# Full-height matmuls without a reader in the second layer's attention of a two-layer transformer kernel

## The chip, the cores and the metric

The kernel runs on one Trainium2 chip, on all 8 of its cores (two dies, cores 0 to 3 and 4 to 7). The metric is the device time in microseconds (us) of the slowest core. Each core computes its own share and no core waits for another, so the time is that of the core that happens to be last.

## The reference

Two layers over x of shape (2, 1024, 512). In each, the input is normalised, and x gets the sum of an attention and a feed-forward part of the same normalised input:

```python
xn = _layernorm(x, axis=-1)
x = x + _L0_attn_ref(xn, ...) + _L0_ffn_ref(xn, ...)
xn = _layernorm(x, axis=-1)
x = x + _L1_attn_ref(xn, ...) + _L1_ffn_ref(xn, ...)
```

Layer 0 has 32 query heads of width 16 on one key and value head, and a gated feed-forward of width 1376. Layer 1 is what the change touches:

```python
scores = jnp.einsum('bqhd,bkhd->bhqk', xq, xk) / math.sqrt(HEAD_DIM)   # 32 heads on 8 key heads, rotary
scores = jnp.where(causal[None, None], scores, -jnp.inf)
probs = jax.nn.softmax(scores.astype(jnp.float32), axis=-1)
out = jnp.einsum('bhqk,bkhd->bqhd', probs, xv).reshape(b, s, N_HEADS * HEAD_DIM)
return out @ Wo
```

and its feed-forward part is a linear layer (`x @ W_base.T + b_base`) plus a rank-16 correction from the two best of eight experts.

## The kernel before, in words

Four cores share a batch of 1024 tokens. In layer 0 each core works on its whole batch. In layer 1 it computes keys and values for all 1024 tokens and queries, attention and output for the 256 tokens that it owns. Each engine has its own program, written out in order; semaphores tie them together. TensorE does what its program says in that order, and an instruction that waits holds up all behind it.

Layer 1's attention takes the eight key heads in four pairs (`PAIRS`), the two heads of a pair in the upper and the lower 64 partitions of the same tiles. The matmuls of one head (`row` items and scores) are therefore 64 partitions high (`tile_position=(r, 0)`, r 0 or 64). It has three kinds of work:

- **Items** (`item1`, TensorE L1585, VectorE L1243). A `row` item computes for one head and one query tile t all scores against 128 (t + 1) keys (L1601), and VectorE reduces them to their maximum under the mask (L1259). There are 16 per pair. A `turn` item transposes a pair's maxima (TensorE L1594); VectorE splits them into two parts (L1099, L1101), and four DMAs of the SP queue (L661) put them into the query operand's extra rows, so that the scores come out with the maximum already taken off. 68 items in all: 64 rows and 4 turns. Row items with t below 4 are small and use PSUM bank 4 alone; the large ones use banks 5 and 6, and among the first eight every second one banks 2 and 3 (`item_at1`). An item waits until VectorE has read the item before it in the same bank (`item1_done`).
- **Scores** (`scores1`, L1605). 96 tiles, 24 per pair: a matmul of 64 partitions (L1618) and on the diagonal a small one that adds the mask (L1621). ScalarE takes the exponential (L1001). Four banks go round, so tile `at` waits for the exponential of tile `at - 4`. The first tile of a pair also waits for the DMAs of the pair's maxima (`m_in1`), and tile 2 for the sum into `own` (`own_done`, VectorE L1281).
- **Values** (`values1`, L1625): for each pair and key tile 8 matmuls that sum into bank 7 (L1636). At the end of a pair ScalarE copies the bank (L994). From there the softmax sums go by DMA to a table, are inverted on VectorE (L1267), spread on TensorE (`sums1`, L1651) and multiplied in (L1272), and then the output projection follows (`output1`, L1660).

The order on TensorE is plain code. The first 23 items (`AHEAD1`) are issued ahead of the scores, behind the last two matmuls of the linear layer (`base`, L1504): 11 after the seventh and 12 after the eighth. Then come two transposes (L1679) and two matmuls (L1682) of the rank-16 part, and then the loop over the 96 score tiles, in which the other 45 items are spread over the first 64 tiles (`items1_behind`, `SPREAD1`). The projections that go before (`project1`, L1523 to L1534) use banks 2 and 7; ScalarE copies them out and counts `pj_done`.

## Time and profile before

| what | us |
|---|---|
| median of three runs | 813.83 (807.87 to 813.89) |
| the profiled execution | 821.44 |
| its span, on core 5, the slowest | 819.6 |
| span of its quickest core, 7 | 798.7 |
| TensorE busy on core 5 | 762.9 (93%) |
| VectorE, ScalarE busy on core 5 | 511.3, 408.4 |

The span runs from the first to the last instruction of a core; the profiled execution's time is 1.8 us longer. The profile gives the TensorE clock as a share of the full 2.4 GHz that was granted; 0.50 is the 1.2 GHz level. Matmuls are pipelined, so a TensorE that shows busy is not one at its peak. In the chain of waits, each step is followed back to what released it.

### The profile page before, as it was taken

The numbers are of one execution on the slowest core, as the hardware profiler recorded it, in microseconds if no ns is written. First come the engines' busy times: TensorE is split into PE (matmuls) and PEld (weight loads), VectorE is DVE, ScalarE is ACT, GpSimd is POOL, SyncE is SP. The second block draws the span as 40 slices with busy tenths as digits, with TensorE's granted clock in tenths as the row PEclk, the third lists the DMA queues.
The fourth block names the chain that finished last, engine by engine and source line by source line (L and its number), as shares of the span: only waits on it lengthen the run. The fifth ranks groups of instructions, "written<-read, shape, count | busy, mean of one in ns | idle before, by whom it ended". The sixth has DMA issues, their size and how long they took to land.

```text
span 819.6 us, 10986 instructions; the slowest of 8 cores (798.7 to 819.6 us)
## 1 busy us (share of the span) xinstructions
PE 762.9 (93%) x4162; PEld 429.1 (52%) x4162; DVE 511.3 (62%) x673; ACT 408.4 (50%) x775; POOL 142.2 (17%) x119
## 2 busy tenths in 40 slices
PE   3999999999999999999999999999998989888895
PEld 2778777767777534333333334444433465535542
DVE  5422365465456688888888887756865027867631
ACT  3442212212221388777777777755767632126551
POOL 2253333223435302000000100100001011120000
PEclk9888888889999999999999999999999979869897
DMA  8469644555432250000000000000000041730000
GB/s 223 123 165 197 133 112 108 119 125 130 104 78 52 56 156 8 8 9 8 8 9 8 8 9 8 8 2 9 7 8 3 7 134 53 160 59 9 9 9 34
DMA packets 52340, 50.78 MB, mean 62 GB/s; under 512 B 9760, under 2 KB 36960, under 8 KB 52288
## 3 DMA queue, kind: packets, MB, share of 16 engines
q1 hardware_dynamic: 52160, 50.01, 24.9%
q8 instruction: 33, 0.54, 0.3%
q14 instruction: 19, 0.16, 0.1%
q10 hardware_dynamic: 128, 0.07, 0.0%
HBM read 39.47 MB, written 6.95 MB: 57 GB/s over the span
## 4 chain that ended last, share of the span: by engine, by line
PE 85%; ACT 5%; DVE 4%; issue 3%; DMA 1%; SPq 1%; POOL 0%; ACTq 0%; DVEq 0%
PE ps L1547 15%; PE ps L1476 14%; PE ps L1407 12%; PE ps L1301 11%; PE ps L1302 10%; PE ps L1303 10%; ACT buffer L951 3%; PE ps L1636 2%; PE ps L1618 2%; PE ps L1601 2%; PE ps L1363 1%; PE ps L1660 1%; PE ps L1523 1%; DVE buffer L1110 1%; PE ps L1312 1%
## 5 line engine op out<-in xcount | busy, mean ns | idle before, releaser
L1110 DVE TENSOR_REDUCE buffer<-ps 128x1 f32<-128x1024 f32 x256 | 303.3, 1219 | 93.2 <-PE ps L1407 92.2
L951 ACT ACTIVATE buffer<-ps 128x512 f32<-128x512 f32 x512 | 268.5, 601 | 107.6 <-PE ps L1476 107.5
L1476 PE MATMUL ps<-buffer 64*128 64x512 f32 x512 | 168.3, 470 | 10.5 <-ACT buffer L951 10.3
L1407 PE MATMUL ps<-buffer 64*128 64x512 f32 x512 | 163.2, 426 | 2.4 <-DVE buffer L1110 2.4
L724 POOL TENSOR_TENSOR buffer<-buffer 128x512 fp32r<-128x512 f32 (+5 forms) x58 | 103.1, 1793 | 314.5 <-ACT buffer L835 140.3
L1476 PEld LDWEIGHTS ps<-buffer 64*128 64x128 f32 x512 | 67.8, 184 | 158.6 <-ACT buffer L951 138.4
L1301 PE MATMUL ps<-buffer 128*128 128x512 f32 (+2 forms) x336 | 144.0, 429 | 3.0 <-POOL buffer L724 1.5
L1302 PE MATMUL ps<-buffer 128*128 128x512 f32 (+2 forms) x336 | 139.0, 414 | 0.0
L1303 PE MATMUL ps<-buffer 128*128 128x512 f32 (+2 forms) x336 | 138.6, 412 | 0.0
L1547 PE MATMUL ps<-buffer 128*17 128x512 f32 x1024 | 135.6, 601 | 1.0 <-ACT buffer L951 0.7
L1407 PEld LDWEIGHTS ps<-buffer 64*128 64x128 f32 x512 | 83.1, 187 | 30.5 <-issue 12.9
L1301 PEld LDWEIGHTS ps<-buffer 128*128 128x128 f32 (+2 forms) x336 | 67.0, 199 | 32.8 <-issue 14.5
L1303 PEld LDWEIGHTS ps<-buffer 128*128 128x128 f32 (+2 forms) x336 | 67.3, 200 | 15.8
L1302 PEld LDWEIGHTS ps<-buffer 128*128 128x128 f32 (+2 forms) x336 | 67.4, 200 | 13.3
L896 ACT ACTIVATE buffer<-ps 128x512 f32<-128x512 f32 (+1 forms) x22 | 13.1, 597 | 117.4 <-PE ps L1303 117.4
L1259 DVE CUSTOM_DVE_ANT_0 buffer<-ps,buffer 128x640 f32<-128x640 f32 (+3 forms) x64 | 46.2, 755 | 17.4 <-PE ps L1601 17.0
L1001 ACT ACTIVATE buffer<-ps 128x512 f32<-128x512 f32 (+3 forms) x96 | 40.9, 498 | 28.9 <-PE ps L1621 26.1
L1146 DVE TENSOR_TENSOR buffer<-buffer,ps 128x512 f32<-128x512 f32 (+1 forms) x22 | 15.1, 688 | 59.2 <-PE ps L1303 59.2
L835 ACT ACTIVATE buffer<-buffer 128x1024 fp32r<-128x1024 f32 (+1 forms) x22 | 22.9, 1040 | 55.3 <-DMA buffer<-in_wgu 55.3
L1601 PE MATMUL ps<-buffer 64*128 64x512 f32 (+3 forms) x96 | 33.7, 456 | 6.4 <-DVE buffer L1259 5.0
L1547 PEld LDWEIGHTS ps<-buffer 128*17 128x17 f32 x1024 | 17.1, 95 | 39.3 <-ACT buffer L951 20.2
L1618 PE MATMUL ps<-buffer 64*128 64x512 f32 (+3 forms) x96 | 28.1, 443 | 2.2 <-DMA buffer<-buffer 1.8
(128 smaller groups left out, 480.9 us busy)
## 6 DMA issues: line engine op xcount, KB each, us to landing
buffer<-in_wgu SPq DMA_DIRECT2D x40, 256.0 KB, 5.2
buffer<-qparts SPq DMA_DIRECT2D x72, 128.0 KB, 5.6
buffer<-in_wdn SPq DMA_DIRECT2D x20, 256.0 KB, 2.8
qparts<-buffer SPq DMA_DIRECT2D x16, 256.0 KB
buffer<-in_x SPq DMA_DIRECT2D x8, 256.0 KB, 5.3
buffer<-buffer SPq DMA_DIRECT2D x64, 32.0 KB
buffer<-kparts SPq DMA_DIRECT2D x12, 128.0 KB, 4.0
buffer<-buffer SPq DMA_DIRECT2D x80, 4.0 KB
```

Source lines behind the costliest of these rows:

```text
L724: pool.tensor_tensor(raw_lo, raw, hi.bitcast(F32), ALU.subtract).then_inc(done, 1)
L951: act.activation(prob[at % P_RING], bank(at % S_RING), ACT.Exp, scale=SCALE).then_inc(p_ready, 1)
L1110: dve.tensor_reduce(maxes[b % 2][:, h * TPC + a:h * TPC + a + 1], src, AX_X, ALU.max).then_inc(item_done, 1)
L1259: dve.tensor_tensor_reduce(out=masked[j % 2][:, 0:w], in0=src[:, 0:w], in1=q_mask2[:, N - w:N], scale=1.0, scalar=LOWEST, op0=ALU.add, op1 ...
L1301: pe.matmul(dst, hi_w, hi_x, start=start, stop=False)
L1302: pe.matmul(dst, hi_w, lo_x, start=False, stop=False)
L1303: return pe.matmul(dst, lo_w, hi_x, start=False, stop=stop)
L1407: last = pe.matmul(dst[:, k0:k0 + CH], q_slot[n][r:r + HALF, c, h % 2, a * P:(a + 1) * P].bitcast(F32R), k_max[r:r + HALF, k0:k0 + CH].bit ...
L1476: pe.matmul(bank(at % S_RING), k_slot[r:r + HALF, kt * P:(kt + 1) * P].bitcast(F32R), q_slot[n][r:r + HALF, c, h % 2, :].bitcast(F32R), st ...
L1547: mm = pe.matmul(bank(7)[32 * h:32 * h + DH + 1, :], v0[:, kt, :], prob[(HG * quad + h) % P_RING], start=(kt == 0), stop=(kt == TT - 1), t ...
L1601: last = pe.matmul(dst[:, k0:k1], q_slot1[p][r:r + HALF, t * P:(t + 1) * P].bitcast(F32R), k_slot1[p][r:r + HALF, k0:k1].bitcast(F32R), st ...
L1618: last = pe.matmul(dst[:, a:CH], k_slot1[p][r:r + HALF, kt * P:(kt + 1) * P].bitcast(F32R), q_slot1[p][r:r + HALF, cols].bitcast(F32R), st ...
```

## The change

A helper `keep_clock` issues `n` matmuls of 128 partitions, 128 columns of weights and 512 moving columns, from the constant table `sel` read as bf16, into a bank that is begun anew by the next matmul there. It is called at three places: twice after each of the 23 items ahead of the loop (into bank 7), once ahead of each `row` item's own matmuls after those (into the item's own bank, behind the wait for that bank; 42 rows), and once in each of the score tiles 81 to 90 (into bank 4). That makes 46 + 42 + 10 = 98 calls of `pe.matmul`. A fourth call, with `n` = 0, does nothing. A wait for all projections' copies (`pj_done`) is also put ahead of the seventh matmul of the linear layer, since bank 7 was the projections'.

```diff
+IDLE_AHEAD, IDLE_GAP, IDLE_ROW = 2, 0, 1
+IDLE_LAST = range(81, 91)
...
+            def keep_clock(dst, n):
+
+                table = sel[:, :, :].rearrange("p a q -> p (a q)").bitcast(BF16)
+                for _ in range(n):
+                    pe.matmul(dst, table[:, 0:P], table[:, 0:CH], start=True, stop=True)
...
                     r = HALF * e
+                    if j >= AHEAD1:
+                        keep_clock(dst[:, 0:CH], IDLE_ROW)
                     for k0 in range(0, P * (t + 1), CH):
...
             for i in range(BASE_EARLY, BASE_NEXT):
                 base(i)
+            pe.wait_ge(pj_done, len(PJ))
             ahead = 0
             for i in range(BASE_NEXT, OT * KC):
                 base(i)
                 while ahead < AHEAD1 * (i + 1 - BASE_NEXT) // (OT * KC - BASE_NEXT):
                     item1(ahead)
+                    keep_clock(bank(7), IDLE_AHEAD)
                     ahead += 1
...
+            keep_clock(bank(7), IDLE_GAP)
             for at in range(len(TILES1)):
...
                     output1(OUT1_AT[at])
+                if at in IDLE_LAST:
+                    keep_clock(bank(4), 1)
                 for p, kt in steps1_behind(at):
                     values1(p, kt)
```

On TensorE, at the first items ahead of the loop, the program before reads (L1504 `base`, L1601 `row` items; in brackets what an instruction waits for):

```order
L1504 MATMUL ps<-buffer 128x512 x5
L1601 MATMUL ps<-buffer 128x512 [waits q_sorted]
L1601 MATMUL ps<-buffer 128x128
L1601 MATMUL ps<-buffer 128x128 [waits q_sorted]
L1601 MATMUL ps<-buffer 128x512 [waits pj_done]
L1601 MATMUL ps<-buffer 128x128
L1601 MATMUL ps<-buffer 128x128 [waits item1_done]
```

and now (L1512 `base`, L1611 `row` items, L1507 the new matmuls):

```order
L1512 MATMUL ps<-buffer 128x512 x4
L1512 MATMUL ps<-buffer 128x512 [waits pj_done]
L1611 MATMUL ps<-buffer 128x512 [waits q_sorted]
L1611 MATMUL ps<-buffer 128x128
L1507 MATMUL ps<-buffer 128x512 x2
L1611 MATMUL ps<-buffer 128x128 [waits q_sorted]
L1507 MATMUL ps<-buffer 128x512 x2
L1611 MATMUL ps<-buffer 128x512 [waits pj_done]
L1611 MATMUL ps<-buffer 128x128
L1507 MATMUL ps<-buffer 128x512 x2
L1611 MATMUL ps<-buffer 128x128 [waits item1_done]
```

Each item is followed by two of the new matmuls, and the first of these that bank 7 takes stands behind the moved wait.

On TensorE in the loop over score tiles, at its start, before (L1618 and L1621 scores, L1601 items):

```order
L1618 MATMUL ps<-buffer 128x512 [waits mask2,tables1,m_in1_0]
L1621 MATMUL ps<-buffer 128x128
L1618 MATMUL ps<-buffer 128x512
L1621 MATMUL ps<-buffer 128x128
L1601 MATMUL ps<-buffer 128x512 [waits item1_done]
L1601 MATMUL ps<-buffer 128x256
L1618 MATMUL ps<-buffer 128x512 [waits own_done]
L1601 MATMUL ps<-buffer 128x256 [waits item1_done]
```

and now (L1628 and L1631 scores, L1611 items, L1507 the new matmuls):

```order
L1628 MATMUL ps<-buffer 128x512 [waits mask2,tables1,m_in1_0]
L1631 MATMUL ps<-buffer 128x128
L1628 MATMUL ps<-buffer 128x512
L1631 MATMUL ps<-buffer 128x128
L1507 MATMUL ps<-buffer 128x512 [waits item1_done]
L1611 MATMUL ps<-buffer 128x512
L1611 MATMUL ps<-buffer 128x256
L1628 MATMUL ps<-buffer 128x512 [waits own_done]
L1507 MATMUL ps<-buffer 128x512 [waits item1_done]
L1611 MATMUL ps<-buffer 128x256
```

The wait for the bank now stands on the new matmul, and the item's own matmuls come behind it; scores and values keep their places.

## Rows read from the trace of the kernel before

**Rows 1.** Spans of cores and the mean granted clock of TensorE.

```profile
core 1: 812.1 us, clock 0.959
core 3: 817.4 us, clock 0.937
core 5: 819.6 us, clock 0.931
```

**Rows 2.** Stretches of core 5: busy time of each engine, granted clock, DMA share, GB/s.

```profile
710.00:720.00 10.00, 9.17 (x21) 4.86 (x22) 8.09 (x26) 0.00 (x0) 2.44 (x4) 0.59 0.96 172
720.00:730.00 10.00, 7.54 (x18) 3.93 (x17) 7.17 (x22) 0.56 (x2) 1.73 (x2) 0.50 0.04 11
730.00:740.00 10.00, 9.06 (x61) 4.29 (x63) 6.95 (x15) 5.36 (x12) 4.59 (x4) 0.88 0.39 70
770.00:780.00 10.00, 9.59 (x62) 4.75 (x58) 5.81 (x13) 6.15 (x15) 0.00 (x0) 0.66 0.05 14
```

**Rows 3.** Timeline of core 5, items ahead of the loop: start, us, instruction, idle before.

```profile
718.86 0.56 DVE L1259 CUSTOM_DVE_ANT_0 buffer<-ps,buffer 128x384 f32<-128x384 f32 x1 [1.51 <-PE ps L1601]
...
725.36 2.74 SPq L661 DMA_DIRECT2D buffer<-buffer  x4
...
727.50 0.96 DVE L1259 CUSTOM_DVE_ANT_0 buffer<-ps,buffer 128x768 f32<-128x768 f32 x1 [0.89 <-PE ps L1601]
...
728.56 3.62 PE L1682 MATMUL ps<-buffer 128*128 128x512 f32 x4
...
732.11 0.59 PE L1618 MATMUL ps<-buffer 64*128 64x512 f32 x2
```

**Rows 4.** Chain of waits of core 5: start, us, what.

```profile
654.81 0.23 PE ps L1302
...
704.03 0.61 ACT buffer L924
...
724.70 0.84 PE ps L1601 x2
...
747.70 1.78 DMA buffer<-buffer
```

**Rows 5.** Timeline of core 6: the second, third and fourth turn.

```profile
728.44 0.28 PE L1594 MATMUL ps<-buffer 128*16 128x128 f32 x1 [0.22 <-DVE buffer L1259]
...
746.20 0.28 PE L1594 MATMUL ps<-buffer 128*16 128x128 f32 x1 [0.22 <-DVE buffer L1259]
...
762.57 0.27 PE L1594 MATMUL ps<-buffer 128*16 128x128 f32 x1 [1.79 <-DVE buffer L1259]
```

**Rows 6.** Stretch of core 6 from its second to its fourth turn.

```profile
728.40:762.60 34.20, 28.77 (x362) 16.45 (x362) 23.72 (x64) 20.92 (x50) 0.00 (x0) 1.00 0.04 11
```

**Rows 7.** Timeline of core 2: the second and third turn.

```profile
733.91 0.30 PE L1594 MATMUL ps<-buffer 128*16 128x128 f32 x1 [0.19 <-DVE buffer L1259]
...
752.95 0.30 PE L1594 MATMUL ps<-buffer 128*16 128x128 f32 x1 [0.19 <-DVE buffer L1259]
```

**Rows 8.** Stretch of core 2 between these two turns.

```profile
733.90:753.00 19.10, 17.59 (x194) 9.99 (x194) 12.55 (x34) 10.75 (x27) 0.00 (x0) 0.81 0.04 10
```

**Rows 9.** Timeline of core 5: the third and fourth turn.

```profile
762.53 0.28 PE L1594 MATMUL ps<-buffer 128*16 128x128 f32 x1 [0.22 <-DVE buffer L1259]
...
781.27 0.27 PE L1594 MATMUL ps<-buffer 128*16 128x128 f32 x1 [1.66 <-DVE buffer L1259]
```

**Rows 10.** All 96 score matmuls, first to last start; core 1, core 3, core 5.

```profile
L1618 PE MATMUL ps<-buffer x96: 217/471/792, 716.8 to 794.2; 64*128 64x512 f32 x48, 64*128 64x384 f32 x16, 64*128 64x256 f32 x16, 64*128 64x128 f32 x16
...
L1618 PE MATMUL ps<-buffer x96: 232/527/793, 715.9 to 799.0; 64*128 64x512 f32 x48, 64*128 64x384 f32 x16, 64*128 64x256 f32 x16, 64*128 64x128 f32 x16
...
L1618 PE MATMUL ps<-buffer x96: 217/441/792, 732.1 to 801.8; 64*128 64x512 f32 x48, 64*128 64x384 f32 x16, 64*128 64x256 f32 x16, 64*128 64x128 f32 x16
```

**Rows 11.** Stretch of core 3 in the loop.

```profile
760.00:770.00 10.00, 9.79 (x103) 5.29 (x100) 6.92 (x18) 6.54 (x15) 0.00 (x0) 0.81 0.05 14
```

**Rows 12.** Stretch of core 1 late in the loop.

```profile
770.00:780.00 10.00, 10.00 (x103) 6.15 (x95) 1.79 (x3) 3.77 (x10) 0.00 (x0) 0.50 0.01 3
```

## The prediction

> **What bounds the kernel now.** I read the cores' spans first. The time is that of the last core, and the cores run the same program: the quickest needs 798.7 us, core 1 812.1, core 3 817.4, core 5 819.6, and their mean granted clocks are 0.959, 0.937 and 0.931 [rows 1]. So what makes a core last is largely its TensorE clock. Next I read the stretches of the last part, where the change stands. On core 5 the clock is at its lower level, 1.2 GHz, from about 712 to 732 us (0.59, 0.50 and 0.88 of full in three stretches of 10 us), and again for some 7 us around 773 (0.66) [rows 2]. TensorE is not idle there (9.17 and 7.54 of 10 us busy), but what it does ahead of the fall are short matmuls of 64 partitions with waits between them.
>
> The part has two pieces. Ahead of the loop, VectorE is the engine that works and TensorE the one that is waited for at times: VectorE stood idle 1.51 and 0.89 us for an item's matmuls [rows 3]. In the loop the coupling of the engines can be read from the time between two turns, 17 items apart, the same work on every core. At full clock that is 17.76 us and for the last, shorter step 16.37 [rows 5], with TensorE busy 28.77 of 34.2 us [rows 6]. On core 2 the clock was 0.81 [rows 8] and the same 17 items took 19.04 [rows 7], 1.28 more; had TensorE alone set the pace, 17.76 / 0.81 would have been 21.9, or 4.2 more. So a lengthening of TensorE's work by a quarter comes through to about 0.31. On core 5 the last step took 18.74 instead of 16.37 [rows 9]: 2.4 us lost to 6.8 us at half clock ((1 - 0.66) / 0.5 x 10). Work of 4.4 us took 6.8, so a doubling of TensorE's work comes through to 0.54.
>
> From that the loop at full clock: core 5's 96 score tiles took 69.7 us from first to last start [rows 10], less 2.4 is 67.3. Core 1 took 77.4 and core 3 took 83.1.
>
> **The change part by part.** *The price of one new matmul.* 512 columns at full height follow each other at 0.23 us at full clock and two 64-partition ones took 0.84 at half, so 0.42 each [rows 4]. The weights' load is taken as covered by the matmul before it; if it isn't, 0.33.
>
> *Ahead of the loop (46 matmuls).* If the clock stays up, 23 x 2 x 0.23 = 10.6 us are added to TensorE. Per large and small item VectorE needs some 1.6 us (0.96 + 0.56 for the two sizes seen, and reads of the result), and TensorE 1152 columns on average plus four new matmuls, 0.5 + 0.9 = 1.4, so they fit in VectorE's shade, barely. What falls away is the two longest waits of VectorE, 1.51 + 0.89, and half of the 3.62 us of the rank-16 matmuls: 4.2 in all. But the first scores also wait for the first maxima, and their DMAs are issued from 725.36 on, 2.74 us for four, and land 1.78 after [rows 3, 4]. They can start earlier only by VectorE's wait ahead of the turn, 1.5 us: 723.9 + 2.74 + 1.78 = 728.4 instead of the 732.11 at which the scores begin. That leaves 3.7 us. From below the gain is nothing (the items stay bound by VectorE and the DMAs), from above 4.2. I take 3.7.
>
> *The moved wait* costs nothing: ScalarE's last copy ends at 704.6 [rows 4], and four matmuls of the linear layer still stand ahead of the wait.
>
> *In the loop (42 + 10 matmuls).* 52 x 0.23 = 12.0 us of TensorE's work. In a stretch of 34.2 us TensorE had 5.4 us without work [rows 6], and about 33 rows' worth of 0.23, 7.6 us, is to go in; so part must show. Each of the 42 stands behind the wait for its bank and ahead of the item's own matmuls, thus on the way from TensorE to VectorE; queued behind it are the item, the next scores and values, for which VectorE and ScalarE wait. Late in the loop there is no idle time at all (10.00 of 10 us on core 1, at half clock [rows 12]). By the share of 0.31 the 52 cost 3.7 us, by 0.54 they cost 6.5; I take 5. The ends are 0, all in the gaps, and 52 x 0.33 = 17, all on the path with their loads. A gain below 0 is not to be had from the work itself; what the clock gives is counted apart.
>
> *What the clock gives in the loop.* If it stays up throughout, core 5 gets 2.4 us back, core 1 gets 77.4 - 67.3 = 10.1. Core 3 was at 0.81 for part of the loop [rows 11]; if it stays there, it would need 67.3 x 19.04 / 17.76 = 72.1, so it gets 11.0; its new matmuls are dearer, 52 x 0.28 x 0.54 = 8, and its gain ahead of the loop some 3. The end behind the loop stays as it is.
>
> A rule that speaks against the change: there is a third state beside the two levels, 0.81, on cores 2 and 3 [rows 8, 11], while core 6 had full clock [rows 6]. The Trainium skill ("TensorE: Matmul & The Clock Gate", section "Seeing it yourself") has a peak-current limiter that takes a whole die to 13/16 of its clock once three of its cores run dense matmuls, and says that operands of all zeros or ones don't trip it. More work on TensorE on all cores would then bring on just this state; but the table `sel` holds only zeros and ones, which read as bf16 are zeros and ones too, so by the same rule the added matmuls are the harmless kind.
>
> **The sum.** For core 5 of the profiled execution: 821.4 - 3.7 - 2.4 + 5 = 820.3. For core 1, whose span and the 1.8 us around it make 813.9, which is the median of the runs shown: 813.9 - 3.7 - 10.1 + 5 = 805.1. For core 3: 819.2 - 3 - 11 + 8 = 813.2. The profiled execution is 0.9% above the median because core 5 reached the loop late (first score 732.1 us, against 716.8 on core 1 [rows 10]), which has nothing to do with this part. In a common run the last core will be of the kinds of 1 and 3, so I take the middle, **809 us**, 0.6% faster than 813.83. The forecast's own range is 803 to 814. About 1% is what a measurement of this kernel can tell from no change.
>
> **The rivals.**
>
> *The new matmuls disappear in TensorE's gaps.* For it: VectorE and ScalarE are busy 23.7 and 20.9 of 34.2 us in the loop and TensorE waits for both of them. Against it: at 0.81 the same work did take longer. Then the 5 us fall away: 804. Chance 0.20.
>
> *The new matmuls are all on the path* (the one that ends slower). Place: each of the 42 behind its bank's wait and each of the 10 in a stretch without idle time. Price 12 to 17 us instead of 5. Against the gains of 3.7 and, mean of cores 1 and 3, 10.5, the change breaks even at 14.2, that is at 0.27 us for each of the 52. With the loads on the path, 17: 813.8 - 14.2 + 17 = 816.6. For it: the full array is taken, so the two heads' matmuls of 64 partitions can't stand beside it. Against: the shares of 0.31 and 0.54. Chance 0.12.
>
> *The lower clock state spreads.* More cores fall to 0.81 in this part. By core 2, the loop then takes 72.1 instead of 67.3, and the new matmuls 8 instead of 5: 809 + 4.8 + 3 = 816.8 on a core that had neither before. For it: two cores are there without the change. Against: core 6 and core 5 keep full clock with TensorE almost as busy. It is this that the limiter of the Trainium skill's page above would do. Chance 0.12.
>
> *The clock falls as before.* The change doesn't do what it is written for: the lower level comes at 712 us and stays. Then each pair of items takes TensorE 1.0 + 1.7 = 2.7 us instead of VectorE's 1.6, so 11.5 x 1.1 = 12.7 are lost ahead of the loop, and the loop's 5 too: 831. For it: before, the level stayed low for 20 us with TensorE busy most of the time. Against: that level ended just when the rank-16 matmuls, full height and without gaps, had run (728.56 to 732.1 [rows 2, 3]), and the new ones are of full height and without gaps. Chance 0.06.
>
> **How the numbers follow.** The forecast gets the remaining 0.50. Faster by over 1% is below 805.7: 0.17 of the second case's and 0.15 of the forecast's chance, 0.32. Slower by over 1% is above 822: the last case, and some 0.09 from the two before it and from runs in which a core comes late as core 5 did: 0.15. That leaves 0.53. The range of 800 to 820 holds the forecast, the gaps' case and most of the two that end near 817; the ends of the loop's cost, 0 and 17 us, are 804 and 821.
>
> **What would show it.** Right: in the stretches from the first item to the end of the loop the granted clock stands at 1.00 (or 0.81) and not at 0.50 on all cores; the first score comes some 24 us after ScalarE's last copy of a projection instead of 28 (704.0 to 732.1 [rows 3, 4]); the time between two turns on a core at full clock goes from 17.76 to about 19.5; TensorE's idle time there shrinks from 5.4 in 34.2 us to nearly none; cores 1 and 3 of before come closer to the others. Wrong: half clock in the part in spite of the change, a turn-to-turn time at 17.8 or below (the gaps hold all of it) or above 21 (they hold nothing), or 0.81 on cores that had full clock.

## The result, and the profile after

In the same comparison the changed kernel took 843.81 us (median of four runs, 842.96 to 846.22) against 813.86 before: a ratio of 1.0397 with an interval of 1.0335 to 1.046. The ratio is taken from undisturbed runs alone, without the one of 891.46 us that the four before hold. The kernel is slower by 4%; 809 had been predicted, within 800 to 820. The profiled execution took 844.33 us.

The cores of that execution, with their mean granted clock, four of the eight:

```profile
core 0: 822.1 us, clock 0.989
core 5: 820.5 us, clock 0.987
core 6: 840.0 us, clock 0.948
core 7: 842.0 us, clock 0.943
```

Cores 0 to 5 all lie between 819.8 and 823.6. Beside [rows 1] the mean clock of cores 1, 3 and 5 has risen (core 5 from 0.931 to 0.987, cores 1 and 3 to 0.987 and 0.989), and their time hasn't fallen: 821.8, 822.1 and 820.5. There are two things to explain: six cores with the clock at full in this part, none of which is below 819.8, where before the quickest needed 798.7; and two cores that need 20 us more.

The stretches of core 0: all from the first item to the first score, then the loop over the score tiles in two pieces (start and end, length, busy time of TensorE's matmuls PE and weight loads PEld, of VectorE, ScalarE and GpSimd with the number of instructions, granted clock, DMA share, GB/s):

```profile
690.70:717.00 26.30, 25.03 (x89) 9.19 (x88) 18.23 (x52) 0.56 (x2) 5.24 (x5) 1.00 0.47 96
717.00:776.60 59.60, 57.58 (x500) 28.48 (x499) 32.47 (x86) 29.12 (x65) 4.58 (x4) 1.00 0.06 12
776.60:804.40 27.80, 26.52 (x262) 13.77 (x261) 6.16 (x12) 14.79 (x33) 0.00 (x0) 1.00 0.03 7
```

The clock stands at 1.00 in all three; the 0.50 of [rows 2] is gone. But TensorE now has no idle time to speak of: 84.1 us busy of 87.4 in the loop, where core 6 before was busy 28.8 of 34.2 [rows 6]. The same program on core 7, ahead of its first item and in the same two pieces of the part:

```profile
660.00:670.00 10.00, 9.06 (x34) 5.62 (x33) 7.69 (x24) 4.00 (x8) 3.18 (x10) 0.81 0.11 28
...
692.70:722.10 29.40, 28.94 (x91) 10.24 (x90) 17.59 (x51) 0.55 (x2) 4.15 (x4) 0.81 0.42 77
722.10:822.20 100.10, 97.56 (x761) 47.15 (x760) 38.63 (x97) 44.34 (x97) 4.57 (x4) 0.80 0.04 8
```

The loop takes 100.1 us there against 87.4 on core 0. The 0.81 began at 655.1, 38 us before the first new matmul is issued (693.24). The 0.80 of the loop is a mean: 92.5 us at 0.81, 6.1 at half clock (from 799.0 on) and 1.5 at full.

Where in the loop the time went is read from ScalarE's exponentials, one for each score tile. The timeline of core 0, ScalarE, at the 1st, 65th, 81st and 95th of them (start, duration of the group, instruction, idle time before):

```profile
717.63 2.59 ACT L1003 ACTIVATE buffer<-ps 128x512 f32<-128x512 f32 x5 [1.94 <-PE ps L1631]
...
779.92 2.79 ACT L1003 ACTIVATE buffer<-ps 128x512 f32<-128x512 f32 x7 [2.20 <-PE ps L1631]
...
790.87 0.38 ACT L1003 ACTIVATE buffer<-ps 128x256 f32<-128x256 f32 x1 [0.19 <-PE ps L1631]
...
804.84 0.45 ACT L1003 ACTIVATE buffer<-ps 128x128 f32<-128x128 f32 x2 [0.24 <-PE ps L1631]
```

and of core 6 before, which had full clock in the first piece (all but 0.3 us) and in the last:

```profile
716.51 3.81 ACT L1001 ACTIVATE buffer<-ps 128x512 f32<-128x512 f32 x8 [3.80 <-PE ps L1621]
...
764.21 1.85 ACT L1001 ACTIVATE buffer<-ps 128x512 f32<-128x512 f32 x4 [2.52 <-PE ps L1621]
...
779.41 0.38 ACT L1001 ACTIVATE buffer<-ps 128x256 f32<-128x256 f32 x1 [0.18 <-PE ps L1621]
...
787.82 0.45 ACT L1001 ACTIVATE buffer<-ps 128x128 f32<-128x128 f32 x2 [0.23 <-PE ps L1621]
```

Three pieces come out of each. The **first 64 tiles**, where the 42 items with a new matmul stand: 779.92 - 717.63 = 62.3 us against 47.7, so 14.6 more, 0.35 for each new matmul. The **middle** (65th to 81st, no new matmuls): 10.95, the time at full clock, against 15.2 on core 6, whose clock fell there. The **late tiles** (81st to 95th, ten new matmuls): 14.0 against 8.4, so 5.6 more, 0.56 for each. Together 20.2 us for 52 new matmuls, 0.39 each.

The turn to turn time of [rows 5], on core 0:

```profile
733.38 0.28 PE L1602 MATMUL ps<-buffer 128*16 128x128 f32 x1 [0.20 <-DVE buffer L1261]
...
756.92 0.28 PE L1602 MATMUL ps<-buffer 128*16 128x128 f32 x1 [0.20 <-DVE buffer L1261]
```

23.54 us instead of 17.76, with 16 rows in between, 0.36 for each: beyond the 21 at which the prediction called itself wrong. And the piece ahead of the loop, core 0, a large and a small item with their new matmuls (L1611 items, L1507 new, L1261 VectorE's maxima):

```profile
695.19 0.61 PE L1611 MATMUL ps<-buffer 64*128 64x512 f32 x2
695.73 0.61 PE L1507 MATMUL ps<-buffer 128*128 128x512 bf16 x2
695.84 0.96 DVE L1261 CUSTOM_DVE_ANT_0 buffer<-ps,buffer 128x768 f32<-128x768 f32 x1 [0.78 <-PE ps L1611]
696.27 0.38 PE L1611 MATMUL ps<-buffer 64*128 64x256 f32 x1
696.58 0.60 PE L1507 MATMUL ps<-buffer 128*128 128x512 bf16 x2
697.12 0.61 PE L1611 MATMUL ps<-buffer 64*128 64x512 f32 x2
```

From large item to large item 1.93 us (starts: 0.54 for the large, 0.54 for two new ones, 0.31 for the small, 0.54 for two more), where 1.4 had been reckoned against 1.6 of VectorE. VectorE waits 0.78 us for the item: TensorE has become the bound there.

The late tiles show most plainly what happens. Core 0, tiles of two heads with the new matmul between them (L1628 and L1631 scores):

```profile
799.32 0.50 PE L1628 MATMUL ps<-buffer 64*128 64x512 f32 x1
799.66 0.23 PE L1631 MATMUL ps<-buffer 64*128 64x128 bf16 x1
799.81 0.10 PEld L1507 LDWEIGHTS ps<-buffer 128*128 128x128 bf16 x1
799.82 0.39 PE L1507 MATMUL ps<-buffer 128*128 128x512 bf16 x1
800.13 0.18 PEld L1628 LDWEIGHTS ps<-buffer 64*128 64x128 f32 x1 [0.23 <-issue]
800.14 0.50 PE L1628 MATMUL ps<-buffer 64*128 64x512 f32 x1
```

and the same kind of place on core 6 before:

```profile
784.33 0.50 PE L1618 MATMUL ps<-buffer 64*128 64x512 f32 x2
784.67 0.23 PE L1621 MATMUL ps<-buffer 64*128 64x128 bf16 x2
784.67 0.20 PEld L1618 LDWEIGHTS ps<-buffer 64*128 64x128 f32 x2
784.71 0.42 PE L1618 MATMUL ps<-buffer 64*128 64x384 f32 x2
```

Before, the two heads' tiles, in the upper and the lower 64 partitions, ran side by side (x2): 0.38 us from one pair of tiles to the next. Now each tile stands alone, and from tile to tile it takes 0.82.

The loads of the weights (PEld) show more. Before, the load for the next pair of tiles begins at 784.67, together with the mask's matmuls. Now the new matmul's load begins 0.16 us after the mask's matmul, and the next tile's load 0.32 us after that, close to the 0.10 of the new one's load and the 0.23 of its columns. On core 0 this distance is 0.32 at all 52 new matmuls of the loop (0.321 to 0.323), 16.7 us in all, where 20.2 were lost. By these times neither the new matmul's load nor the one behind it is covered by the matmul ahead.

### The profile page after: what moved, and what is told of

It is laid out like the page before. It is cut to its first block, busy times and chain, and to the rows that moved or that the text cites. A ratio compares the mean times of both kernels' runs of the same rounds, so it can differ in the third digit from the quotient of the medians.

```text
span 842.0 us, 11182 instructions; the slowest of 8 cores (819.8 to 842.0 us)
## 1 busy us (share of the span) xinstructions
PE 795.5 (94%) x4260; PEld 429.8 (51%) x4260; DVE 513.0 (61%) x673; ACT 410.8 (49%) x775; POOL 143.8 (17%) x119
## 4 chain that ended last, share of the span: by engine, by line
PE 86%; ACT 5%; DVE 4%; issue 2%; SPq 2%; DMA 2%; POOL 0%; ACTq 0%; DVEq 0%
PE ps L1555 15%; PE ps L1478 13%; PE ps L1409 11%; PE ps L1303 9%; PE ps L1304 8%; PE ps L1305 8%; PE ps L1507 4%; PE ps L1611 4%; ACT buffer L953 3%; PE ps L1646 3%; PE ps L1628 2%; PE ps L1670 2%; PE ps L1531 1%; PE ps L1365 1%; PE ps L1537 1%
## 5 line engine op out<-in xcount | busy, mean ns | idle before, releaser
L1112 DVE TENSOR_REDUCE buffer<-ps 128x1 f32<-128x1024 f32 x256 | 303.4, 1220 | 85.0 <-PE ps L1409 84.1
L726 POOL TENSOR_TENSOR buffer<-buffer 128x512 fp32r<-128x512 f32 (+5 forms) x58 | 104.9, 1826 | 293.6 <-ACT buffer L837 119.2
L1303 PE MATMUL ps<-buffer 128*128 128x512 f32 (+2 forms) x336 | 136.7, 407 | 3.8 <-DVE buffer L1066 1.8
L1304 PE MATMUL ps<-buffer 128*128 128x512 f32 (+2 forms) x336 | 131.8, 392 | 0.0
L1305 PE MATMUL ps<-buffer 128*128 128x512 f32 (+2 forms) x336 | 131.1, 390 | 0.0
L1303 PEld LDWEIGHTS ps<-buffer 128*128 128x128 f32 (+2 forms) x336 | 62.0, 184 | 33.1 <-issue 13.5
L1261 DVE CUSTOM_DVE_ANT_0 buffer<-ps,buffer 128x640 f32<-128x640 f32 (+3 forms) x64 | 47.5, 757 | 41.9 <-PE ps L1611 41.5
L1305 PEld LDWEIGHTS ps<-buffer 128*128 128x128 f32 (+2 forms) x336 | 62.1, 185 | 15.1
L1003 ACT ACTIVATE buffer<-ps 128x512 f32<-128x512 f32 (+3 forms) x96 | 43.3, 494 | 52.2 <-PE ps L1631 47.0
L1304 PEld LDWEIGHTS ps<-buffer 128*128 128x128 f32 (+2 forms) x336 | 62.1, 185 | 12.4
L1507 PE MATMUL ps<-buffer 128*128 128x512 bf16 x98 | 38.7, 436 | 1.0 <-DVE buffer L1261 0.7
L1628 PE MATMUL ps<-buffer 64*128 64x512 f32 (+3 forms) x96 | 37.4, 474 | 0.0
L1555 PEld LDWEIGHTS ps<-buffer 128*17 128x17 f32 x1024 | 17.1, 95 | 39.3 <-ACT buffer L953 20.3
```

The source lines that it names most:

```text
L726: pool.tensor_tensor(raw_lo, raw, hi.bitcast(F32), ALU.subtract).then_inc(done, 1)
L1112: dve.tensor_reduce(maxes[b % 2][:, h * TPC + a:h * TPC + a + 1], src, AX_X, ALU.max).then_inc(item_done, 1)
L1261: dve.tensor_tensor_reduce(out=masked[j % 2][:, 0:w], in0=src[:, 0:w], in1=q_mask2[:, N - w:N], scale=1.0, scalar=LOWEST, op0=ALU.add, op1 ...
L1303: pe.matmul(dst, hi_w, hi_x, start=start, stop=False)
L1304: pe.matmul(dst, hi_w, lo_x, start=False, stop=False)
L1305: return pe.matmul(dst, lo_w, hi_x, start=False, stop=stop)
```

## The experiments

The theory (S in the expectations): a new matmul costs more than its columns, because it is 128 partitions high among matmuls that are 64 high; each **change of height** costs time of its own (the loads of the weights are laid bare) and keeps the two heads from running side by side. The main rival: it costs its **columns**, on a TensorE without slack, whatever its height and place. Others: the second matmul at a place, or all of them, go into gaps; the moved wait or the matmuls ahead of the loop cost the time; the clock.

All are measured by the same pieces as above, on cores whose clock was full there, since which cores stand at 0.81 differs from run to run (none to six of the eight). Figures for "ahead" are from the first item to the first score.

**Without the 42 in the loop** (e2_no_row):

```diff
-IDLE_AHEAD, IDLE_GAP, IDLE_ROW = 2, 0, 1
+IDLE_AHEAD, IDLE_GAP, IDLE_ROW = 2, 0, 0
```

> Takes out the 42 new matmuls in the loop's items, keeps the 46 ahead of the loop and the 10 late in it. In the changed kernel the first 64 score tiles take 62.3 us on cores at full clock, against 47.7 to 50.2 before. Theory S (a full-height matmul among the 64-partition ones costs more than its columns, since nothing stands beside it and the weights' load is laid bare): the 64 tiles fall by 42 x 0.35 = 14.6 us, to 47.7 to 50, the upper end where the half clock comes back for some us. Rival C (the matmuls cost just their 512 columns, 0.22 us, and the rest of the loss is from elsewhere, the matmuls ahead of the loop or late in it): they fall by 9 us, to 53.

Measured: ScalarE's exponentials on core 1, 1st and 65th:

```profile
718.27 3.81 ACT L1003 ACTIVATE buffer<-ps 128x512 f32<-128x512 f32 x8 [1.94 <-PE ps L1631]
...
767.34 2.80 ACT L1003 ACTIVATE buffer<-ps 128x512 f32<-128x512 f32 x7 [2.45 <-PE ps L1631]
```

49.1 us for the first 64 tiles, with 3.4 us at half clock among them; the late tiles, unchanged, 14.0. So the 42 are worth 13.2 to 14.6 us, not the 9.7 of their columns (42 x 0.23). On core 2 the clock fell ahead of the loop in spite of its 46 new matmuls (17.1 us at half, 34.1 us ahead instead of 26.4). The whole took 833.3.

**Without the 46 ahead of the loop** (e3_no_ahead):

```diff
-IDLE_AHEAD, IDLE_GAP, IDLE_ROW = 2, 0, 1
+IDLE_AHEAD, IDLE_GAP, IDLE_ROW = 0, 0, 1
```

> Takes out the 46 new matmuls ahead of the loop, keeps the other 52. First item to first score takes 26.4 us in the changed kernel at full clock, and 23.7 before with half clock for some 20 us of it. Theory S: back to some 23.7 with half clock for about 20 us again; the first 64 tiles stay at 62 to 64. Rival (the moved wait costs the 2.7 us): it stays at 26 us, with the half clock in it. Rival H (the clock holds for another reason than the new matmuls): below 21 us at full clock.

Measured: ahead 23.7 us on core 5, with some 20 of them at half clock, as before, though the moved wait is still there: the wait costs nothing. The first 64 tiles took 63.1 on core 4 (2.0 of them at half clock), the late ones 14.0: both costs in the loop are independent of the piece ahead. With the 46 the clock stood at full, and the piece was still 2.6 us longer (26.3 against 23.7). The whole took 843.5, with six cores at 0.81.

**Shorter new matmuls, 128 columns instead of 512** (e4_short):

```diff
-                    pe.matmul(dst, table[:, 0:P], table[:, 0:CH], start=True, stop=True)
+                    pe.matmul(dst[:, 0:P], table[:, 0:P], table[:, 0:P], start=True, stop=True)
```

> All 98 new matmuls stay where they are, with 128 moving columns instead of 512, so 0.16 us fewer each at full clock. Rival C (they cost their columns): the loss goes to a quarter: the 64 tiles 62.3 - 0.75 x 14.6 = 51.4 us, tiles 80 to 95 14.1 - 0.75 x 5.5 = 10.0. Theory S (0.16 us of the 0.35 and of the 0.55 is columns): the 64 tiles 62.3 - 42 x 0.16 = 55.6, tiles 80 to 95 12.5. Both if the clock still holds; if it falls to half, the columns are what holds it.

Measured on core 3, ahead of the loop, for the loop's greater part and for the late tiles:

```profile
689.00:718.00 29.00, 27.51 (x90) 12.59 (x89) 17.85 (x52) 0.56 (x2) 5.34 (x6) 0.59 0.48 94
718.00:793.00 75.00, 72.20 (x516) 37.12 (x516) 35.19 (x92) 30.47 (x66) 4.43 (x4) 0.66 0.02 6
811.60:824.00 12.40, 12.40 (x109) 6.79 (x109) 1.36 (x2) 6.53 (x14) 0.00 (x0) 1.00 0.01 1
```

and the 81st and 95th exponential:

```profile
811.62 0.38 ACT L1003 ACTIVATE buffer<-ps 128x256 f32<-128x256 f32 x1 [0.19 <-PE ps L1631]
...
824.02 0.45 ACT L1003 ACTIVATE buffer<-ps 128x128 f32<-128x128 f32 x2 [0.23 <-PE ps L1631]
```

The clock is at its lower level for most of the first two (0.59 and 0.66), so the first 64 tiles give no price. But in the late tiles it stands at 1.00, and there the theories part: they took 12.4 us (core 2 the same), where S had 12.5 and the columns alone would have given 10.0. With a quarter of the columns a late matmul still costs 0.40 us instead of 0.56; the 0.16 saved is the columns. As many matmuls with 512 columns had left the clock at 1.00 on core 0; with 128 it fell. The whole took 860.0.

**Two new matmuls at every second late tile** instead of one at each (e5_pairs):

```diff
-                if at in IDLE_LAST:
-                    keep_clock(bank(4), 1)
+                if at in IDLE_LAST and at % 2:
+                    keep_clock(bank(4), 2)
```

> The 10 late matmuls stay 10, but stand two behind each second head's scores instead of one behind each tile, so that none is between the two heads of a tile. Tiles 80 to 95 take 14.1 us in the changed kernel, 8.6 before. Theory S (part of the price is that the two heads' matmuls of 64 partitions no longer run side by side, and each change of height lays a load bare): 5 x (0.43 + 0.2) = 3.2, so 11.8 us. Rival C (position doesn't matter): stays at 14.1.

Measured, 81st and 95th exponential on core 2:

```profile
787.49 0.38 ACT L1003 ACTIVATE buffer<-ps 128x256 f32<-128x256 f32 x1 [0.19 <-PE ps L1631]
...
798.86 0.45 ACT L1003 ACTIVATE buffer<-ps 128x128 f32<-128x128 f32 x2 [0.24 <-PE ps L1631]
```

11.4 us instead of 14.0, with the same ten matmuls of the same 512 columns; the first 64 tiles stayed at 62.3. Half the changes of height, about half the cost (3.0 instead of 5.6 above 8.4). The columns can't explain that. The edit does two things at once, since it also lets the two heads' tiles run side by side again; it doesn't part the one from the other.

**A second new matmul at each of the 42 places**, and none late (e7_row2):

```diff
-IDLE_AHEAD, IDLE_GAP, IDLE_ROW = 2, 0, 1
-IDLE_LAST = range(81, 91)
+IDLE_AHEAD, IDLE_GAP, IDLE_ROW = 2, 0, 2
+IDLE_LAST = range(0)
```

> Two new matmuls ahead of each of the 42 row items in the loop instead of one; none late in the loop, those ahead of the loop as in the changed kernel. There, with one, the first 64 score tiles take 62.3 us at full clock, and about 47.7 without. Theory S (the first one pays for the change of height, a load laid bare and the gap in the item's chain; a second one right behind it pays for its 512 columns alone, 0.22): 62.3 + 42 x 0.22 = 71.5 us. Rival P (each costs 0.35, whatever stands beside it): 62.3 + 14.6 = 77. Rival G (TensorE has gaps left that hold some): below 70. Tiles 80 to 95 go back to 8.6 us at full clock in all of them.

Measured: 69.9 us for the first 64 tiles on core 4 (exponentials at 714.13 and 784.01), 8.4 for the late ones. The second matmul at a place adds 7.6 us, 0.18 each, where the first added 0.35. Its load begins 0.015 us after the first one's at all 42 places, so it is covered. That is somewhat below the price of its columns, and at the edge of what the gaps would give (below 70); that it adds as much as the first, 77, is out.

**The 42 at half height**, in the half of the array in which the item's own matmuls run (e8_half; none late):

```diff
-            def keep_clock(dst, n):
+            def keep_clock(dst, n, rows=slice(0, P), at=0):
...
-                    pe.matmul(dst, table[:, 0:P], table[:, 0:CH], start=True, stop=True)
+                    pe.matmul(dst, table[rows, 0:P], table[rows, 0:CH], start=True, stop=True, tile_position=(at, 0))
...
-                        keep_clock(dst[:, 0:CH], IDLE_ROW)
+                        keep_clock(dst[:, 0:CH], IDLE_ROW, slice(r, r + HALF), r)
```

> The 42 matmuls ahead of the row items stay and keep their 512 columns, but are 64 partitions high, in the same half of the array as the item behind them; the late 10 are out, those ahead of the loop stay. Theory S (the height makes them dear: a full-height one empties the array, and the other head's scores can't run beside it): the 64 tiles fall from 62.3 to about 47.7 + 42 x 0.22 = 57, if the clock holds. Rival Q (the place in the item's chain makes them dear, the height doesn't matter): they stay at 62. If the clock falls to half for more than a few us, the height is what holds it, and the time says nothing of the price.

Measured on core 0, the stretch of the loop:

```profile
717.00:789.00 72.00, 65.22 (x751) 37.53 (x749) 39.19 (x98) 42.06 (x97) 4.58 (x4) 1.00 0.07 16
```

and the timeline: the 1st exponential, a place with a new matmul on TensorE, the 65th exponential:

```profile
718.55 3.94 ACT L1003 ACTIVATE buffer<-ps 128x512 f32<-128x512 f32 x8 [1.94 <-PE ps L1631]
...
736.35 0.50 PE L1628 MATMUL ps<-buffer 64*128 64x512 f32 x1 [0.31 <-DMA buffer<-buffer]
736.36 0.39 PE L1507 MATMUL ps<-buffer 64*128 64x512 bf16 x1
736.40 0.46 PE L1611 MATMUL ps<-buffer 64*128 64x256 f32 x1
...
770.14 2.80 ACT L1003 ACTIVATE buffer<-ps 128x512 f32<-128x512 f32 x7 [2.45 <-PE ps L1631]
```

51.6 us for the first 64 tiles: the same 512 columns now cost 0.093 us each instead of 0.35. The new matmul starts 0.01 us after the other head's scores and runs beside them. TensorE has idle time again (busy 65.2 of 72.0). The clock stays at 1.00 through the loop on cores 0 and 1; on cores 2 to 5 it was at half for 3.4 to 6.8 us of it. This is cheaper than the theory had it (57). The whole took 827.5 (median of three): in the profiled execution cores 6 and 7 stood at 0.81, with 17.1 us at half clock, and needed 84.4 us for a loop that took 71.2 on core 0.

**Full height behind full height** (e12_values: e8 and 18 more, 128 high, each right behind a step of values, whose matmuls are 128 high):

```diff
                     for k0 in range(0, P * (t + 1), CH):
...
+                    if at < SPREAD1 and steps1_behind(at - 1):
+                        keep_clock(scores_bank1(at), 1)
```

> As the kernel with 64-partition matmuls ahead of the loop's row items (first 64 tiles 51.6 us at full clock there), with 18 full-height ones of 512 columns more, each right behind a step of value matmuls, which are 128 partitions high, and ahead of the next scores, in the bank that these write next. Theory S (what is dear is the change of height and the heads kept from running side by side, neither of which these add): 18 x 0.22 = 4 us, so 55.6. Rival F (a full-height matmul of 512 columns costs 0.35 wherever it stands): 18 x 0.35 = 6.3, so 57.9.

Measured: 56.2 us for the first 64 tiles on core 2 (exponentials at 715.88 and 772.08), 4.6 more than with the half-height ones alone, 0.26 for each of the 18. Where the height has to change at that place anyway, a full-height matmul costs near its columns: nearer to the theory (55.6) than to the 0.35 of a full-height one among items (57.9).

**The change of height alone** (e13_switch: e8 and, ahead of each of the 42, one matmul 128 high with 32 columns):

```diff
                     if j >= AHEAD1:
+                        table = sel[:, :, :].rearrange("p a q -> p (a q)").bitcast(BF16)
+                        pe.matmul(dst[:, 0:32], table[:, 0:P], table[:, 0:32], start=True, stop=True)
                         keep_clock(dst[:, 0:CH], IDLE_ROW, slice(r, r + HALF), r)
```

> As the kernel with 64-partition matmuls ahead of the loop's row items (first 64 tiles 51.6 us at full clock), and ahead of each of these 42 one more, of full height and only 32 moving columns (0.013 us of columns). It adds the change of height and takes next to no columns. Theory S, in the form that the array must run empty at each change of height and the loads can't be hidden: 0.17 to 0.26 us each as in the full-height one of 512 columns (0.35) less its columns (0.18 to 0.22 as the second of two cost) or less the 0.09 of the low one: 51.6 + 42 x 0.13 to 0.26 = 57 to 62.5. Rival N (it is the 512 columns over which the other head stands still, not the change): 42 x 0.03 = 1.3, so 53.

Measured: the timeline of core 1, between the 1st and the 65th exponential a place with new matmuls (L1633 the scores' mask, L1609 the 32 columns, L1507 the half-height one):

```profile
714.52 2.45 ACT L1003 ACTIVATE buffer<-ps 128x512 f32<-128x512 f32 x5 [1.94 <-PE ps L1633]
...
730.06 0.23 PE L1633 MATMUL ps<-buffer 64*128 64x128 bf16 x1
730.22 0.19 PE L1609 MATMUL ps<-buffer 128*128 128x32 bf16 x1
730.34 0.39 PE L1507 MATMUL ps<-buffer 64*128 64x512 bf16 x1
...
774.95 1.85 ACT L1003 ACTIVATE buffer<-ps 128x512 f32<-128x512 f32 x4 [3.07 <-PE ps L1633]
```

60.4 us instead of 51.6: 8.8 us for 42 matmuls that have a sixteenth of the columns, 0.01 us, each. That is 0.21 us for a change to full height and back, the small matmul's own load among it; at full clock slightly less, as 1.9 us of the piece were at half clock (core 2, with 1.2, took 60.1: 0.20). The timeline shows the two halves of it: 0.16 us from the mask to the small matmul and 0.12 from there to the next. Less the columns (by the 0.23 for 512 of the prediction 0.06 and 0.01) 0.10 and 0.11 are left. The kernel as a whole (868.8 us, median of three) says nothing on this, since four other cores fell to the lower clock level for 17 to 89 us of the loop.

Four more runs looked for a version that keeps the clock for less.

**One instead of two behind each item, none in the loop** (e6_ahead1):

```diff
-IDLE_AHEAD, IDLE_GAP, IDLE_ROW = 2, 0, 1
-IDLE_LAST = range(81, 91)
+IDLE_AHEAD, IDLE_GAP, IDLE_ROW = 1, 0, 0
+IDLE_LAST = range(0)
```

> One new matmul behind each of the 23 items ahead of the loop instead of two, and none in the loop. Theory S: with one, TensorE's share per pair of items falls by 2 x 0.22 us and VectorE hardly waits, so first item to first score takes 26.4 - 11 x 0.44 = 21.5 us at full clock, against 23.7 before and 26.4 with two; the loop goes back to 69.6 to 78 us with falls to half clock in it. As a whole 2 us faster than before on a core at full clock. Rival (the clock falls with one matmul per item): half clock ahead of the loop for some 17 us and 27 us or more.

Missed. The piece ahead on core 4, and a little beyond on both sides:

```profile
687.00:722.00 35.00, 32.66 (x66) 12.48 (x67) 19.26 (x55) 0.55 (x2) 6.29 (x6) 0.56 0.39 83
```

The clock fell here: 30.7 us at half on cores 0 and 4 and 32.9 on core 1, and the piece took 34.5 to 35.4 us; on cores 5 to 7 26.9 with 10.2 at half. One new matmul behind each item is worse than none: the clock fell, and the work was done at the lower level with the new matmuls added to it. The six runs took 825.3 to 844.8, those of the kernel before in the same comparison 820.6 to 887.9; that is too wide for a ratio, and no gain can be read from it.

**One behind each item, and four at the start of pairs two to four** (e9_gap), ahead of the wait for the pair's maxima:

```diff
+                if at and at % PAIR_TILES == 0:
+                    pe.wait_ge(p1_ready, at - S_RING1 + 1)
+                    keep_clock(scores_bank1(at), IDLE_GAP)
```

(with `IDLE_AHEAD, IDLE_GAP, IDLE_ROW = 1, 4, 0` and none late)

> As the kernel with one new matmul behind each item ahead of the loop, and four more at the start of each of the pairs 2 to 4, ahead of the first scores' wait for the DMAs of the maxima, in the bank that these scores write next; no others in the loop. Theory S: there TensorE waits 1 to 2 us for the DMAs anyway and all that is ahead has been done, so 12 matmuls cost nothing, and where they hold the clock, the loop takes 67 to 68 us on cores at full clock instead of 69.6 to 78; 4 to 8 us faster than before as a whole. Rival (the falls of the clock in the loop come from other stretches too): the loop keeps falls and takes 69 to 75.

Inconclusive: six cores stood at 0.81. On core 3, which did not, the piece ahead took 34.3 us with 30.7 at half, and the clock fell in the loop all the same (14.1 us for the middle instead of 10.95, 6.8 at half); on core 2 it was at half for 34.1 us of the loop. That is what the rival had (falls from other stretches too). The median was 844.86, again with no ratio.

**All of them at half height** (e10_half_all), two for each of the 22 rows among the first 23 items, in the item's own half and bank and ahead of its matmuls, one in the loop, none late:

```diff
-                    if j >= AHEAD1:
-                        keep_clock(dst[:, 0:CH], IDLE_ROW)
+                    keep_clock(dst[:, 0:CH], IDLE_ROW if j >= AHEAD1 else IDLE_AHEAD, slice(r, r + HALF), r)
...
-                    keep_clock(bank(7), IDLE_AHEAD)
```

> All new matmuls 64 partitions high, in the item's own half and bank and ahead of its own matmuls: two for each of the first 23 items, one for each row item in the loop, none late. Theory S: ahead of the loop the change of height is gone, two matmuls of 512 columns per item stay, 0.43 us in the item's chain: first item to first score 23 to 25 us if the clock holds, the loop 71 as in the kernel with 64-partition ones in the loop. Rival (height is what holds the clock ahead of the loop): half clock there for 17 us or more, and 33 us from first item to first score.

Measured: ahead of the loop the clock fell. Core 0, from 700 to 710:

```profile
700.00:710.00 10.00, 10.00 (x29) 4.64 (x28) 4.82 (x13) 0.00 (x0) 3.11 (x3) 0.50 0.36 87
```

Cores 0 and 5 needed some 32 us ahead of the loop with 29 at half clock, cores 1, 4 and 6 25.3 with 10.2. The five runs took 818.9 to 905.8, those of the kernel before 809.4 to 894.6, with no ratio.

**Only the 42 at half height** (e11_half_loop): e8 without the 46 ahead:

```diff
-                    keep_clock(bank(7), IDLE_AHEAD)
```

> Only the 42 matmuls of 64 partitions ahead of the loop's row items are left, none ahead of the loop and none late. Theory S: first item to first score as before, 23.7 us with half clock, and the loop 71 to 73 us on all cores at full clock, where it was 69.6 to 77.4 before: the cores come closer together, and the whole is within 1% of before, rather faster, since the slowest core is the one that lost most. Rival: without the matmuls ahead of the loop the clock enters the loop low and the loop takes over 75 us.

Measured: 814.59 us against 818.44, a ratio of 0.9959 with an interval of 0.9902 to 1.0016: no difference from the kernel before. The loop took 72.4 or 72.5 us on four cores, as the scores on core 0 show (first and last start):

```profile
L1628 PE MATMUL ps<-buffer x96: 217/440/790, 714.2 to 786.7; 64*128 64x512 f32 x48, 64*128 64x384 f32 x16, 64*128 64x256 f32 x16, 64*128 64x128 f32 x16
```

and the piece ahead 23.7 to 24.0 on the six cores not at 0.81, as before. The other loops were longer than the 71 to 73 expected: 74.7 and 78.5 us on cores 3 and 4, with 8.5 and 17.6 at half clock, and 79.8 and 81.4 on cores 6 and 7, at 0.81. Without its dear matmuls the change is as fast as the kernel before, and no faster. No version that beats both was found.

## Why the prediction was wrong, by its own steps

**That the cores differ by their clock, and that the new matmuls hold it: right.** On six cores the granted clock is 1.00 through the whole part, and the middle piece of the loop, where core 6 of before fell, takes the 10.95 us of full clock. The loop's 67.3 us at full clock stands as well: 47.7, 10.95 and 8.4, its three pieces before, are 67.1 from the 1st to the 95th exponential. So the gain stands too: 10.1 us for a core such as core 1 of before, 2.4 for one such as core 5. One reading of the clock was too broad: the low mean of core 5, 0.931, comes in the main from 161 us at 0.81 from 21.3 us on, far ahead of this part.

**The failed step: "In the loop … by the share of 0.31 the 52 cost 3.7 us, by 0.54 they cost 6.5; I take 5."** They cost 20.2. The share was read from how the loop stretches when the clock falls. There all matmuls get longer alike, and the order in which they stand beside each other stays. A matmul of another height is a different thing: the change of height costs time on both sides of it. With it failed the sentence behind the price, "The weights' load is taken as covered by the matmul before it": the load was bare, and 0.32 us passed from it to the next load at each of the 52, nearly the prediction's own 0.33 for that case, with none of it hidden. A change there and back with next to no columns costs 0.21 (e13), the same 512 columns without a change 0.09 (e8), a late one with a quarter of the columns still 0.40 (e4), and e5 (half the changes, half the cost), e7 (0.18 for a second one at the same place) and e12 (0.26 where the height changes anyway) agree. Whether the array must run empty at the change or only the load has to wait, these runs don't part. The last ten cost 0.56 each, more than 0.32: there the two heads' tiles had run side by side for 0.38 us, and the new matmul set them one behind the other. That part of it is read from the timeline and by the difference, not tried by itself. The Trainium skill ("TensorEngine Tiling (Array Packing)", section "Tiling Modes") states that a change of the tiling mode drains TensorE, and that different tiles can load and multiply in parallel; the 0.21 us of e13 and the 0.09 of e8 agree with both.

The upper end of that term was 17 us, all on the path with their weights' loads bare, and the measured 20.2 lies beyond it. That rival, **"the new matmuls are all on the path"**, was thus the nearest, and it named the mechanism ("the full array is taken, so the two heads' matmuls of 64 partitions can't stand beside it"). It broke even at 0.27 us for each of the 52, and 0.39 was measured. It should have had more than 0.12: its case rested on the only thing that told the new matmuls from those around them, and the shares held against it came from the loop as it stood.

**"so they fit in VectorE's shade, barely" and "I take 3.7": wrong too, by the timeline for the same reason.** A pair of items takes TensorE 1.93 us instead of 1.4, more than VectorE's 1.6. Its 3072 columns, 0.23 for 512, make 1.4; the other 0.5 is near four loads, one for each two new matmuls (0.10) and one for each item (0.18). No run tried this by itself. From ScalarE's last copy of a projection to the first score core 0 needs 30.5 us (686.49 to 717.03), not 24; from first item to first score 26.3, where e3, without the 46, needs 23.7 with 20 us of it at half clock. So the higher clock bought nothing ahead of the loop, and 2.6 us were lost instead of 3.7 gained.

**"The moved wait costs nothing": right** (e3).

With the measured terms the sum for a core at full clock, from core 1 of before, is 813.9 + 2.6 - 10.1 + 20.2 = 826.6; the six cores took 822.1 to 825.9, their spans with the 2.3 us around them in this execution. That alone would have been slower by about 1.5%.

**The other 18 us (825.9 to 844.3): two cores at 0.81, as before.** "The lower clock state spreads" did not happen in this execution: in this part cores 6 and 7 had it, and before the change cores 2 and 3 [rows 8, 11]. What failed is again the price. The sum for core 3 gave such a core 813.2, with 72.1 + 8 = 80.1 us for the loop; core 7 took 100.1, and ahead of the loop 29.4 against 22.6 on core 3 before. With these two, 819.2 + 6.8 + 17.0 (100.1 against 83.1) is 843.0, near the 844.3. From turn to turn at 0.81 core 7 took 26.32 us (740.14 to 766.46), 1.12 times the 23.54 of full clock, where before it was 1.07 (17.76 to 19.04, [rows 5, 7]): each row's new matmul costs 0.46 there instead of 0.36, and TensorE has less idle time in which to hide it. So the dear matmuls also make that level dearer.

What starts the level stays open; the new matmuls did not start it in the executions kept. In every trace that has it, it had begun 14.8 us or more before the core's first new matmul, and kernels with the new matmuls had from none to six cores in it. Whether they make it likelier for a later execution can't be told. In the change's execution it took cores 6 and 7 while cores 4 and 5 of the same die were at full clock: the rule that the prediction cites from the Trainium skill ("TensorE: Matmul & The Clock Gate", section "Seeing it yourself"), a limiter that takes a whole die, does not fit that, and the measurement decides. By the same rule the prediction called the added operands harmless; the Trainium skill says it of operands that are all zeros or all ones, while `sel` holds both, and no run here tries it.

**"The clock falls as before"** did not happen on six cores of the profiled execution of the change; cores 6 and 7 were at half clock for 7.0 and 6.1 us late in the loop. With fewer, shorter or half-height matmuls it did (e4, e6, e10), and on single cores even with all 46 (e2 and e5: 17.1 us at half and 34.1 us ahead). Where it happens, the piece ahead is some 8 us longer (34.1 against 26.3); 12.7 had been reckoned.

## What to carry to other kernels

A matmul that shares nothing with its neighbours isn't priced by its columns: before adding one, see whether those around it are of the same height and run side by side, look in the trace whether its weights' load begins during the matmul ahead of it, and price the bare load and the lost pairing (here 0.35 to 0.56 us against 0.23 for the columns). A share read from how a stage stretches at a lower clock holds for work of the kind that is there, not for work of another kind put between. And a clock that is held is worth only what its falls had cost on the path, here 2.4 to 10 us, which is the first thing to compare with the price of holding it.

## What was not expected of the hardware

- A change from 64 to 128 partitions and back costs 0.20 to 0.21 us with next to no columns (e13), and 512 columns in the item's own half only 0.09 (e8).
- From the load of a full-height matmul among 64-high ones to the next load 0.32 us passed, at all 52 places; behind a matmul of its own height the load came 0.015 us after that one's (e7).
- With matmuls 64 high the clock stood at 1.00 through the loop on two cores of e8, and at 0.50 ahead of it in e10, where with those of full height it stood at 1.00 on core 0 of the change. With 128 columns instead of 512 it was 0.59 and 0.66 (e4).
- One new matmul behind each item is worse than none: 26.9 to 35.4 us ahead of the loop instead of 23.7, on the cores not at 0.81 (e6).
- The 0.81 level took pairs of cores (0 and 1, 2 and 3, 4 and 5, 6 and 7), in every trace that has it, and began on the two cores of a pair 0.2 us apart, counted from each one's start: one pair here (6 and 7, with 4 and 5 at 0.99 on the mean), three pairs in e3.
